# Tokenizer to the first norm of attention 1 with channels on the partitions

**Profiler page.** The page is one execution under the profiler, slowest core; times in us unless marked ns, Lnnn a source line. Parts: engine busy times, 40 slices in busy tenths (PEclk is TensorE's granted clock), DMA queues, the critical chain, the costliest instruction groups (busy, mean ns, idle before and its releaser), DMA issues.

```text
span 128.2 us, 3044 instructions; the slowest of 8 cores (126.7 to 128.4 us)
## 1 busy us (share of the span) xinstructions
PE 116.6 (91%) x1173; PEld 102.6 (80%) x1173; DVE 67.6 (53%) x186; ACT 40.7 (32%) x116; POOL 30.4 (24%) x48
## 2 busy tenths in 40 slices
PE   6699688999999999989888999979999999999970
PEld 6697455889999999678777798758989899988960
DVE  0003473600564666748518578888667868652422
ACT  4005335234221115100101233644425456535310
POOL 8501300100144000107006400161180117225201
PEclk9999999999999999999999999999999999999997
DMA  2999999999999999999999762971001100000000
GB/s 55 228 286 289 324 334 322 327 359 327 336 333 335 350 275 234 234 254 424 337 302 334 282 259 75 342 324 51 6 0 37 40 0 0 5 0 0 0 5 23
DMA packets 7439, 25.79 MB, mean 201 GB/s; under 512 B 1349, under 2 KB 2457, under 8 KB 6145
## 3 DMA queue, kind: packets, MB, share of 16 engines
q1 hardware_dynamic: 7136, 25.33, 62.0%
q10 hardware_dynamic: 290, 0.28, 0.7%
HBM read 24.86 MB, written 0.07 MB: 194 GB/s over the span
## 4 chain that ended last, share of the span: by engine, by line
PE 71%; DVE 11%; issue 7%; DMA 4%; POOL 3%; ACT 1%; POOLq 0%; DVEq 0%; ACTq 0%
PE f_bank L930 8%; PE f_bank L955 7%; PE f_bank L701 5%; PE f_bank L556 5%; DMA scratch<-in_patches 4%; PE a_bank L543 4%; PE a_bank L724 3%; POOL rstd L467 3%; PE a_bank L665 3%; PE a_bank L906 3%; PE a_bank L584 2%; PE f_bank L543 2%; PE s_bank L724 2%; PE s_bank L858 2%; PE a_bank L890 2%
## 5 line engine op out<-in xcount | busy, mean ns | idle before, releaser
L467 POOL TENSOR_TENSOR rstd<-var_eps,minus_half 72x1 f32<-72x1 f32 x14 | 8.4, 603 | 81.5 <-DVE var_eps L1231 73.9
L930 PE MATMUL f_bank<-x,w 128*128 128x72 f32 x128 | 21.5, 260 | 0.2 <-ACT x L1162 0.2
L930 PEld LDWEIGHTS f_bank<-x,w 128*128 128x128 f32 x128 | 19.0, 191 | 1.4 <-issue 0.8
L556 PE MATMUL f_bank<-zeros 128*128 128x128 f32 x132 | 18.5, 292 | 1.5 <-DVE zeros L1266 1.1
L556 PEld LDWEIGHTS f_bank<-zeros 128*128 128x128 f32 x132 | 17.4, 206 | 2.8 <-DVE zeros L1266 1.1
L955 PE MATMUL f_bank<-w,hid 128*72 128x128 f32 x96 | 17.6, 274 | 0.0
L1174 ACT ACTIVATE hid<-f_bank,bias 128x72 f32<-128x72 f32 x32 | 10.2, 319 | 14.8 <-PE f_bank L930 14.5
L701 PE MATMUL f_bank<-xt,w 128*128 128x72 f32 x72 | 11.6, 257 | 0.0
L1229 DVE BATCH_NORM_STATS2 stats<-a_bank 72x6 f32<-72x256 f32 x4 | 1.7, 428 | 17.0 <-PE a_bank L665 7.3
L701 PEld LDWEIGHTS f_bank<-xt,w 128*128 128x128 f32 x72 | 10.4, 191 | 0.0
L955 PEld LDWEIGHTS f_bank<-w,hid 128*72 128x72 f32 x96 | 10.1, 145 | 0.0
(11 more groups left out here) (215 smaller groups left out, 227.9 us busy)
## 6 DMA issues: line engine op xcount, KB each, us to landing
w<-in_weights SPq DMA_DIRECT2D x10, 1024.0 KB, 21.2
w<-in_weights SPq DMA_DIRECT2D x6, 768.0 KB, 21.1
w<-in_weights SPq DMA_DIRECT2D x9, 512.0 KB, 17.4
w<-in_weights SPq DMA_DIRECT2D x11, 256.0 KB, 16.7
w<-in_residuals SPq DMA_DIRECT2D x5, 288.0 KB
w<-w SPq DMA_DIRECT2D x18, 36.0 KB
scratch<-in_patches ACTq DMA_DIRECT2D x1, 216.0 KB, 5.5
kc<-in_constants SPq DMA_DIRECT2D x1, 208.0 KB, 9.7
```

The costliest lines, as they stand in the source:

```text
L467: nc.gpsimd.tensor_tensor(rstd[:, n:n + 1], var_eps[:, n:n + 1], minus_half[:], ALU.pow).then_inc(rstd_ready, 1)
L556: nc.tensor.matmul(o[:, 0:P], zeros[:], zeros[:], start=True, stop=True)
L930: product = nc.tensor.matmul(up_place(j), weight(f"e{e}_up", k, FF, slice(P * j, P * (j + 1))), x1[:, k], start=k == 0, stop=k == C - 1)
```

**Timings so far.**

| what | before |
| --- | --- |
| time, three executions | 131.41, 131.70, 135.16 us |
| span of the profiled execution (its own time was not recorded beside it) | 128.2 us on the page, cores 126.7 to 128.4 us |
| busy in the span: PE, weight loads, VectorE, ScalarE, GpSimd | 116.6, 102.6, 67.6, 40.7, 30.4 us |
| matmuls with zeros (line 556) | 132 instructions, 18.5 us |
| granted TensorE clock, mean of a core | 0.995 to 1.000 |
| DMA share of 20 to 60 us | 1.00, at 311 to 335 GB/s |

**Reference program.**

```python
h = silu(patchify(x) @ W1 + b1) @ W2 + b2                       # tokens x 256
h = h + attn0(layernorm(h))                                     # layer 0
h = h + moe0(layernorm(h))
h = h + attn1(layernorm(h))                                     # layer 1, not touched behind its first norm
h = h + ffn1(layernorm(h))                                      # four encoder experts, not touched

def attn0(src):
    q, k, v = split(norm(src, g1, be1) @ qkv_w + qkv_b)         # 16 heads of 16
    qf, kf = elu(q) + 1, elu(k) + 1
    y = (qf @ (kf.T @ v)) / max(qf @ kf.sum(tokens), 1e-6)      # for each head and image
    x = src + y @ out_w + out_b
    return x + gelu(norm(x, g2, be2) @ w1 + b1) @ w2 + b2       # 256 -> 1024 -> 256

def moe0(x):                                                    # 2 shared and 16 routed experts, 256 -> 128 -> 256
    shared = sum(gelu(x @ up[e].T) @ down[e].T for e in 2 shared)
    probs = softmax(x @ router_w.T)                             # the 4 largest are kept, not rescaled
    return shared + sum(gate[r] * (gelu(x @ up[r].T) @ down[r].T) for r in 16 routed)
```

**Change tried.** From the tokenizer's second product to the norm ahead of attention 1 the channels stay on the partitions and the tokens along the free axis. Every product there but k and v has the weights as the stationary block, cut into two blocks of 128x64 ("strips") that write partitions 0 to 63 and 64 to 127 of the same bank. Means over channels are products with a constant block of 1/256; the variance is a product of the squares with the same constant, brought to the tokens' partitions for the root on GpSimd and spread again over 128 rows by a product (`rstd_to_rows`). In the feed-forward layer the up products take the centred and gained input, and the root is multiplied onto their result; in the mixture the first six experts do so, and the other twelve take the scaled input. The down products of all 18 experts add up in one bank, after the activations have been multiplied with gates that products have spread over the rows (`gate_rows`). The router's exponential is made of ScalarE's tanh instead of a power on GpSimd. Up and down products are no longer interleaved. The filler for three norms goes ("norm1", "norm2", "norm3"), and the first fillers change in form and number. In the diff, lines taken away are shown above in the kernel before.

```diff
-WARM = {"load": 11, "part0": 4, "part1": 1, "norm0": 1, "y": 2, "norm1": 9, "norm2": 9, "norm3": 6, "probs": 13, "heads": 2,
-        "norm4": 8}
+WARM = {"load": 5, "part0": 2, "norm0": 2, "y": 2, "probs": 13, "heads": 2, "norm4": 8}
+STRIP = P // 2
...
+            pool.wait_ge(bias_dma, 16)
+            nc.gpsimd.tensor_copy(xg[:, :, T:], bias[:, bcol["be2"][0]:bcol["be2"][0] + C].unsqueeze(2)).then_inc(be2_set, 1)
+            spread_root(2)
             pool.wait_ge(shape_dma, 16)
             for i in range(IMG):
...
+                nc.gpsimd.tensor_copy(vx[:, :, i, P:], kc[tokens, K_IMAGE + i:K_IMAGE + i + 1].unsqueeze(1)
+                                      .to_broadcast([T, C, 1])).then_inc(ones_set, 1)
+            for _ in range(3):
...
+                spread_root()
...
+            def strips_warm(o, wait):
+                for _ in range(WARM[wait]):
+                    for q in (0, STRIP):
+                        nc.tensor.matmul(o[q:q + STRIP, 0:D], zeros[:, 0:STRIP], zeros[:], start=True, stop=True)
+            def strips(o, block, rhs, start, stop):
+                for q in (0, STRIP):
+                    last = nc.tensor.matmul(o[q:q + STRIP], block(slice(q, q + STRIP)), rhs, start=start, stop=stop)
+                return last
+            def features(o, name, k, n, at, rhs, start, stop):
+                return strips(o, lambda f: weight(name, k, n, slice(at + f.start, at + f.stop)), rhs, start, stop)
+            def mean(src, two=False):
+                for c in range(C):
+                    if two and c == 0:
+                        t.more(h_ready_act)
+                    elif two or c == 0:
+                        t.more(h_ready)
+                    last = strips(mean_rows, lambda f: mean_of[:], src[:, c], c == 0, c == C - 1)
+                last.then_inc(mean_full, 1)
+            def spread_variance():
+                t.more(squared)
+                for c in range(C):
+                    for q, t0 in ((0, 0), (STRIP, T - STRIP)):
+                        last = nc.tensor.matmul(spread_var[q:q + STRIP], xc_sq[:, c, t0:t0 + STRIP], mean_of[:, 0:1],
+                                                start=c == 0, stop=c == C - 1)
+                last.then_inc(spread_full, 1)
+            def rstd_to_rows(n=1):
+                t.more(spread_rstd)
+                for i in range(n):
+                    last = strips(rstd_full[:, T * i:T * (i + 1)], lambda f: rstd_f[:, i:i + 1].to_broadcast([P, STRIP]),
+                                  kc[:, K_SPREAD:K_IDENT], True, True)
+                last.then_inc(rows_full, 1)
...
+            kv_bank = [None, f_bank[1][0:T, 0:D], f_bank[2][0:T, 0:D]]
+            spread_variance()
+            for j in (1, 2):
+                add_bias(kv_bank[j], "l0_qkv_b", slice(D * j, D * (j + 1)))
+            pe.wait_ge(spread_dma, 16)
+            rstd_to_rows(2)
+            q_rows = a_bank[0][:, 0:C * T]
+            for c in range(C):
+                strips(q_rows[:, T * c:T * (c + 1)], lambda f: row[:, rowat["l0_qkv_b"]][:, P * c + f.start:P * c + f.stop],
+                       first_row[:, 0:T], c == 0, False)
             wait_weight("l0_qkv")
...
+            pe.wait_ge(xn_ready, 1)
+            pe.wait_ge(xn_ready_act, 1)
+            for j, full in ((1, k_full), (2, v_full)):
+                project(kv_bank[j], xt, "l0_qkv", 3 * D, slice(D * j, D * (j + 1)), start=False).then_inc(full, 1)
+            for c in range(C):
+                for k in range(C):
+                    last = features(q_rows[:, T * c:T * (c + 1)], "l0_qkv", k, 3 * D, P * c, xt[:, k], False, k == C - 1 and c == C - 1)
+            last.then_inc(q_full, 1)
...
+            strips_warm(f_bank[0], "y")
+            pe.wait_ge(shape_dma, 16)
+            for c in range(C):
+                pe.wait_ge([q_summed, q_summed_act][c], IMG)
+                last = strips(a_bank[0][:, T * c:T * (c + 1)], lambda f: kc[:, K_BLOCK + f.start:K_BLOCK + f.stop],
+                              q_sum[:, T * c:T * (c + 1)], True, True)
+            last.then_inc(den_full, 1)
             for c in range(C):
                 pe.wait_ge(kv_ready, c + 1)
                 for i in range(IMG):
...
+                    at = slice(T * c + TOK * i, T * c + TOK * (i + 1))
+                    last = strips(a_bank[1][:, at], lambda f: kv[:, c, i, f], q_pos[:, at], True, True)
             last.then_inc(y_full, 1)
...
+            wait_weight("l0_out")
             pe.wait_ge(y_ready, 1)
             for c in range(C):
...
+                for k in range(C):
+                    last = features(sum_f[:, T * c:T * (c + 1)], "l0_out", k, D, P * c, xt[:, k], k == 0, k == C - 1)
+            last.then_inc(sum_full, 1)
+            mean(x_f)
             wait_weight("l0_up")
...
+            pe.wait_ge(be2_set, 1)
+            def ffn_up(j):
+                o = f_bank[j // PER_BANK][:, (T + 1) * (j % PER_BANK):(T + 1) * (j % PER_BANK + 1)]
                 for k in range(C):
...
+                    pe.wait_ge(xg_ready, k + 1)
+                    last = features(o, "l0_up", k, FF, P * j, xg[:, k], k == 0, k == C - 1)
+                if j % PER_BANK == PER_BANK - 1:
+                    last.then_inc(up_full, 1)
+            ffn_up(0)
+            spread_variance()
+            for j in range(1, 5):
                 ffn_up(j)
...
+            rstd_to_rows()
+            for j in range(5, FB):
+                ffn_up(j)
             wait_weight("l0_down")
             for j in range(FB):
...
+                pe.wait_ge(hid_ready, j + 1)
+                for c in range(C):
+                    last = features(sum_f[:, T * c:T * (c + 1)], "l0_down", j, D, P * c, hid[:, j], j == 0 and c == 0,
+                                    j == FB - 1 and c == C - 1)
+            last.then_inc(sum_full, 1)
+            mean(h_f)
             pe.wait_ge(gates_dma, 16 * 3)
...
+            pe.wait_ge(xc_ready, 3)
+            for c in range(C):
+                for q, t0 in ((0, 0), (STRIP, T - STRIP)):
+                    last = nc.tensor.matmul(a_bank[0][q:q + STRIP, 0:ROUTED], xc[:, c, t0:t0 + STRIP], rt[:, c],
+                                            start=c == 0, stop=c == C - 1)
             last.then_inc(router_full, 1)
...
+            def moe_up(e, src):
                 g, j = divmod(e, PER_BANK)
                 _, n = UP_GROUPS[g]
                 wait_weight(f"moe_up{g}")
...
+                o = f_bank[e // MOE_GROUP][:, T * (e % MOE_GROUP):T * (e % MOE_GROUP + 1)]
                 for k in range(C):
...
+                    last = features(o, f"moe_up{g}", k, n * P, P * j, src[:, k], k == 0, k == C - 1)
+                if e % MOE_GROUP == MOE_GROUP - 1:
+                    last.then_inc(moe_up_full, 1)
+            def moe_down(e):
                 g, j = divmod(e, PER_BANK)
...
                 wait_weight(f"moe_down{g}")
...
+                for c in range(C):
+                    last = features(sum_f[:, T * c:T * (c + 1)], f"moe_down{g}", j, D, P * c, act_t[:, e],
+                                    e == 0 and c == 0, e == MOE - 1 and c == C - 1)
+                if e == MOE - 1:
+                    last.then_inc(sum_full, 1)
+            def gate_rows(g):
+                first = MOE_GROUP * g - SHARED
+                for r in range(max(first, 0), first + MOE_GROUP):
+                    at = r - max(first, 0)
+                    last = strips(gate_banks[g][:, T * at:T * (at + 1)],
+                                  lambda f: gates[:, r:r + 1].to_broadcast([P, STRIP]), kc[:, K_SPREAD:K_IDENT], True, True)
+                last.then_inc(gate_rows_full, 1)
+            for e in range(2):
+                moe_up(e, xc)
+            spread_variance()
+            for e in range(2, MOE_GROUP):
+                moe_up(e, xc)
+            rstd_to_rows()
+            pe.wait_ge(unit_ready, 2)
+            for e in range(MOE_GROUP, MOE):
+                moe_up(e, xt)
+            pe.wait_ge(moe_gelu, 1)
+            for e in range(SHARED):
+                moe_down(e)
+            pe.wait_ge(gates_ready, 1)
+            gate_rows(0)
+            gate_rows(1)
+            pe.wait_ge(gated, 1)
+            for e in range(SHARED, MOE_GROUP):
+                moe_down(e)
+            gate_rows(2)
+            for g in (1, 2):
+                pe.wait_ge(gated, g + 1)
+                for e in range(MOE_GROUP * g, MOE_GROUP * (g + 1)):
+                    moe_down(e)
+            mean(h_f)
+            spread_variance()
...
+            def centre(src):
+                t.more(mean_full)
+                v.tensor_tensor(xc[:], src, all_chunks(mean_rows), ALU.subtract).then_inc(xc_ready, 1)
+                t.more(xc_ready)
+            def spread_var_eps():
+                t.more(spread_full)
+                v.tensor_scalar(var_f[:, 0:1], spread_var, LN_EPS, None, ALU.add).then_inc(spread_in, 1)
...
+            dve.wait_ge(tok_sum, C)
```

(171 more changed lines are left out.)

381 lines of the change are left out of this document (146 added, 235 removed).

**Effect.** New time over old: 1.073, so slower.

| what | before | after |
| --- | --- | --- |
| time, median of four executions | 132.54 us (131.41 to 135.16) | 142.77 us (141.24 to 143.75) |
| ratio after to before | | 1.073, 95% interval 1.057 to 1.089: slower |
| spans of the cores, profiled execution | 126.7 to 128.4 us | 135.3 to 141.5 us (execution 143.75 us) |
| granted TensorE clock, mean of a core | 0.995 to 1.000 | 0.885 to 0.958 |

The account below looks back on a forecast made before the run. The serial chain through PE was taken to set the end ahead of attention 1. Savings of 1.5 (attention 0), 3 (feed-forward) and 4 (mixture and norm), together 8.5 us, less 1 for handoffs, gave 124.2 us, range 118.5 to 130.5.

Parts of the forecast that it names:

- Strips overlap and cost 0.14 us a block: Feed-forward layer and mixture: loads of the two half-width strips overlap, so a block with 72 columns moving takes 0.14 us.
- The mixture was put at about 14.2 us without its norm: Mixture: 36 ups 5, 36 downs 5, spreading 16 gates 2.2, start and waits 2; about 18 us with norm, 4 less.
- The serial chain through PE sets the end: Stretch ahead of attention 1: products, and between stages the norms, set the end; 8.5 us saved there together.
- The strongest counter-case: Mixture and feed-forward layer: strip loads do not overlap, 0.21 us a block, mixture 2 us longer; 132.5 us; slower overall given 0.08.
- the missing fillers: Part of the strongest counter-case: without fillers the granted clock falls for some stretch; no size of its own.
- The last norm, put at 3.7 us: Norm behind the mixture, ahead of attention 1: 3.7 us, within about 18 us for mixture and norm.
- Attention 0, put at 1.5 us less: Attention 0, 8.6 us before: two rounds of transposes and copies go, the denominator gets its own short product; 1.5 us less.
- The feed-forward layer, put at 3 us less: Feed-forward layer, 10.0 us before: ups start about 1.5 us earlier, the root hides behind them; about 7 us, 3 less.
- The tokenizer's cheaper product pays for its longer first norm: Tokenizer and first norm: the cheaper product makes up for the longer norm, so no gain or loss was counted.
- 1 us for handoffs: Whole changed stretch: 1 us taken off the 8.5 us saving for handoffs between engines that the sum leaves out.
- The experts are untouched: Experts behind attention 1: not changed, with DMA running ahead of them, so what is saved earlier stays saved.

**Why the prediction was wrong.**

The forecast was 124.2 us: 131.7 less 8.5 us saved ahead of attention 1, plus 1 for handoffs. Measured were 142.77, with attention 1 starting 9 to 12 us later. **The main cause is that TensorE ran out of instructions.** Its program comes to it by DMA in pages of 256 instructions. With strips, each block is twice as many instructions and passes in 0.134 us, so PE used up a page in about 4.3 us, while weight transfers held the DMA queues at a share of 1.0 and PE could begin a new page only at 41.13, 47.86 and 56.02 us, 6.7 and 8.2 us apart. Three stalls of 1.74, 2.37 and 3.94 us followed in the mixture of one core. With the experts' weights held back until the mixture's last product and nothing else changed, the stalls vanished on the slowest core and the mixture took 14.57 us there, for 23.25 on the core with the three stalls, both at the full clock; over all cores it took 14.6 to 16.7 for 23.0 to 25.9.

Point by point:

- **Strips overlap and cost 0.14 us a block: right.** 87 product instructions, four a block, took 2.92 us: 0.134 us a block. The rows that it was worked out from were misread, though: of the eight loads in 0.42 us only four were 64 columns wide and four were 36, so the estimate came out right partly by luck. The mixture was put at about 14.2 us without its norm (5 + 5 + 2.2 + 2) and takes 14.57 where instructions arrive in time. (The Trainium skill, "TensorEngine Tiling (Array Packing)", section "Key Properties", has it that different tiles can execute loads and products in parallel, and this pace agrees.)
- **"The serial chain through PE sets the end": this step failed.** A chain of products and handoffs leaves out what feeds PE its instructions, and the forecast had no term for it; the runs showed 8.05 us of stalls in the mixture of one core. The kernel before passed 4 products with their 4 loads in 0.40 us and so took 13 us for a page; its PE had no such stall in the mixture. The quantity to compare was instructions per microsecond against the load on the DMA queues. Both could be read from the profile of before, but not how late a page comes: that only the runs show.
- **The strongest counter-case named the wrong mechanism.** It had strips that do not overlap, and 132.5 us. It named the missing fillers only in passing and without a term in the sum. The clock is the second cause: the kernel before without the 24 fillers of three norms took 136.87 us, for 131.16 beside it. In the changed kernel, the clock was at half for most of the norm behind the mixture on seven cores, which took 6.7 to 7.4 us there for 5.00 at the full clock. On one of them the fall came after its last stall, of 3.94 us; with the experts' weights held back the clock stayed up there on all cores. With 12 wide fillers put into the changed kernel it took 140.18 us, 2.6 less, with intervals that overlap. The clock also fell ahead of the place of these fillers: attention 0 took 9.2 to 10.3 us on five cores, for 8.25 at the full clock, while the kernel before without its fillers kept 8.61 on every core. Which part of the change caused that fall no run separates.
- **The last norm, put at 3.7 us, takes 5.00 at the full clock**, for 2.73 before. Mean, centring, squares, variance, root, spreading and scaling are a longer string of engines than one statistics instruction, a root, a scaling and a transpose; the products of the biases (0.70 and 1.45 us) also stand ahead of the spreading in PE's order, and the spreading starts 0.95 us after the root's end.
- **Attention 0, put at 1.5 us less, takes 8.25 us for 8.61 at the full clock.** The reciprocal of the denominator now runs over 128x144 elements for 100x16 and takes 1.05 us for 0.25.
- **The feed-forward layer, put at 3 us less, takes 8.8 to 9.7 us for 10.0.** The same two causes took most of the gain. On one core at the full clock the first gelu starts 4.4 us after the sum ahead of it, and then PE stands still for 1.78 us ahead of its last nine products; without that stall its 9.16 us would be 7.4, close to the 7 that were forecast. On another there is no such stall, but the clock is at 0.70, and the first gelu starts after 5.7 us (24.46 to 30.20 us).
- **"The tokenizer's cheaper product pays for its longer first norm": wrong.** Attention 0's projection starts at 14.9 to 16.2 us, for 13.5 to 14.5.
- **1 us for handoffs was too little.** With the experts' weights held back, attention 1 starts at 52.7 to 54.7 us for 54.1 to 55.1: the change is then worth about 1 us and not 7.5, though on most cores this figure still has the half clock of attention 0 or a stall of the feed-forward layer in it.
- **The experts are untouched: right**, 74.1 us from attention 1's projection to the end for 73.3 on the slowest core.

The range, 118.5 to 130.5 us, left no room for late instruction pages or for a fallen clock, and so it missed too.

**What to carry to other kernels.**

Count instructions as a resource of their own: when a change makes products shorter and more numerous while weights stream at full rate, compare how long 256 instructions last with how far apart instruction pages land, and look for waits without a releaser ("issue") a fixed number of instructions apart. Before a filler is dropped, price what the granted clock does behind the gap that it filled. And a norm moved off its short path pays in handoffs between engines: write down each hop of the new chain before a gain is booked for its first hop.

**What the runs showed of the hardware that was not expected.**

- TensorE stands still every 254 to 256 instructions when its program outruns the pages: up to 4.29 us in one stall beside a DMA share of 1.0, none on the slowest core with that share at 0.16. It started again 1.25 to 1.5 us after a late page was complete.
- Whole 128x128 blocks with 72 columns moving kept PE busy for 67.1 of 71.7 us, and the granted clock stayed at its lower level, 1.2 GHz, for all of it. In the kernel of strips it rose again several times ahead of attention 1.
- Fillers of 24 products with zeros were worth 5 to 6 us to a kernel whose PE was busy for 91% of the span.
- A reciprocal on VectorE over 144 columns took 1.05 us, where an addition of the same shape took 0.30.
